# Expert outputs added up by the scattering DMA in two DRAM accumulators

### Which function is being tuned?

```python
# T = 1024 tokens of D = 256, E = 64 experts of M = 176, TOP_K = 6 of 3 groups of 8, CAPACITY C = 96
x = x + attention(layernorm(x))            # 32 heads of 64, linear attention, Wq Wk Wv Wo
x = x + cross_attention(layernorm(x), ctx) # 8 heads, softmax
def ffn(x):                                # of layernorm(x), then x + ffn
    scores = softmax(x @ gate_weight.T)
    topk_w, topk_i = top_k(scores where the token's 3 best groups are, 6)
    flat = topk_i.reshape(-1)
    pos = (place of each pair in its expert's queue)
    slot = flat * C + minimum(pos, C - 1)       # overflow shares the last slot
    tok = arange(T * K) // K
    buf = zeros((E * C, H)).at[slot].set(x[tok]).reshape(E, C, H)
    g = einsum('ech,emh->ecm', buf, Wg)
    u = einsum('ech,emh->ecm', buf, Wu)
    out = einsum('ecm,ehm->ech', silu(g) * u, Wd).reshape(E * C, H)
    yk = out[slot].reshape(T, K, H)
    y = sum(yk * topk_w[..., None], axis=1)
    shared = silu(x @ Sg.T) * (x @ Su.T) @ Sd.T
    return y + shared
```

### What does the change do?

`y_rows` becomes two accumulators of 1280 rows each: 1024 token rows, 64 overflow rows and 96 spare rows, with the rest unused. Even experts scatter into the first, odd ones into the second, and the indirect DMA adds to what stands in the row (`compute_op=ALU.add`). Slots without a token go to spare rows, one each, so that no row occurs twice in a scatter. A scatter waits until the one before it into the same accumulator has landed. At the end SyncE loads both accumulators and DVE adds them to `x_s`, two tiles at a time.

```diff
@@ -45,8 +45,8 @@
 MSP = MS // MH
 RING = 8
 PRING = 8
-YRING = 4
-Y_ROWS = T * TOPK
+SUMS = 2
+SUM_ROWS = 1280
 
 
 class Chain:
@@ -102,7 +102,7 @@
         ctx_rows = ctx_in.rearrange("b d n -> (b d) n")
         h_rows = nc.dram_tensor("h_rows", (T, D), F32, kind="Internal").ap()
         q_rows = nc.dram_tensor("q_rows", (T, D), F32, kind="Internal").ap()
-        y_rows = nc.dram_tensor("y_rows", (Y_ROWS + E, D), F32, kind="Internal").ap()
+        y_rows = nc.dram_tensor("y_rows", (SUMS * SUM_ROWS, D), F32, kind="Internal").ap()
 
         ps = ctx.enter_context(nc.psum_tensor("ps", [P, 8, BANK], F32))
 
@@ -113,10 +113,13 @@
         before_b = sb("before_b", [P, P], BF16)
         iota_e = sb("iota_e", [P, E])
         iota_c = sb("iota_c", [P, CAP])
-        zeros = sb("zeros", [P, TOPK * D // 2])
+        zeros = sb("zeros", [P, 5 * D])
         slot_is_own = sb("slot_is_own", [CAP, 1])
         slot_is_last = sb("slot_is_last", [CAP, 1])
         dst_base = sb("dst_base", [CAP, E])
+        sum_base = sb("sum_base", [CAP, E])
+        spare_row = sb("spare_row", [CAP, 1])
+        spare_own = sb("spare_own", [CAP, 1])
         pair_no = sb("pair_no", [P, TILES, TOPK])
         eps_t = sb("eps_t", [P, 1])
         bo_row = sb("bo_row", [1, D])
@@ -242,8 +246,7 @@
         heT = sb("heT", [MHP, 2, 2, CAP])
 
 
-        y_t = [sb(f"y_t{i}", [P, TOPK * D]) for i in range(YRING)]
-        ysum = sb("ysum", [P, 2, D])
+        y_t = sb("y_t", [P, SUMS, TILES, D])
         over_s = sb("over_s", [E, D])
 
         names = """bo_loaded ctx_loaded gate_loaded sgu_loaded sd_loaded
@@ -261,8 +264,8 @@
         wgu_loaded = [sem(f"wgu_loaded{i}") for i in range(RING)]
         wd_loaded = [sem(f"wd_loaded{i}") for i in range(RING)]
         gathered = [sem(f"gathered{i}") for i in range(RING)]
-        scattered = [sem(f"scattered{i}") for i in range(RING)]
-        y_loaded = [sem(f"y_loaded{i}") for i in range(YRING)]
+        added = [sem(f"added{a}") for a in range(SUMS)]
+        y_loaded = [sem(f"y_loaded{c}") for c in range(TILES // 2)]
         w_loaded = [sem(f"w_loaded{n}") for n in "qkvo"]
         q_stored = [sem(f"q_stored{b}") for b in range(B)]
         q_loaded = [sem(f"q_loaded{i}") for i in range(2)]
@@ -347,11 +350,9 @@
             sp.dma_start(sd_s[0:MH, :, :], sd_in).then_inc(s["sd_loaded"], 16)
 
             sp.wait_ge(s["zeros_ready"], 1)
-            for j in range(TILES):
-                for i in range(2):
-                    rows = P * TOPK // 2
-                    sp.dma_start(y_rows[(2 * j + i) * rows:(2 * j + i + 1) * rows, :].rearrange("(p k) n -> p (k n)", p=P),
-                                 zeros[:, :]).then_inc(s["y_zeroed"], 16)
+            for i in range(SUMS * SUM_ROWS // (5 * P)):
+                sp.dma_start(y_rows[5 * P * i:5 * P * (i + 1), :].rearrange("(p k) n -> p (k n)", p=P),
+                             zeros[:, :]).then_inc(s["y_zeroed"], 16)
 
             def load_expert(e):
                 at_least(sp, s["gu_made"], e - RING + 1)
@@ -400,21 +401,17 @@
             for e in range(RING, E):
                 load_expert(e)
 
-            for i in range(RING):
-                sp.wait_ge(scattered[i], 16 * TURNS)
-            sp.dma_start(over_s[:, :], y_rows[Y_ROWS:Y_ROWS + E, :]).then_inc(s["over_loaded"], 16)
-
-            def load_rows(j):
-                sp.dma_start(y_t[j % YRING][:, :], y_rows[j * P * TOPK:(j + 1) * P * TOPK, :].rearrange(
-                    "(p k) n -> p (k n)", k=TOPK)).then_inc(y_loaded[j % YRING], 16)
-
-            for j in range(YRING):
-                load_rows(j)
+            for a in range(SUMS):
+                sp.wait_ge(added[a], 16 * (E // SUMS))
+            sp.dma_start(over_s[:, :], y_rows[T:T + E, :]).then_inc(s["over_loaded"], 16)
+            for c in range(TILES // 2):
+                for a in range(SUMS):
+                    at = a * SUM_ROWS + 2 * c * P
+                    sp.dma_start(y_t[:, a, 2 * c:2 * c + 2, :], y_rows[at:at + 2 * P, :].rearrange(
+                        "(i p) n -> p i n", p=P)).then_inc(y_loaded[c], 16)
             for j in range(TILES):
                 sp.wait_ge(s["out_ready"], j + 1)
                 sp.dma_start(out[j * P:(j + 1) * P, :], x_s[:, j, :]).then_inc(s["out_stored"], 16)
-                if j + YRING < TILES:
-                    load_rows(j + YRING)
             sp.wait_ge(s["out_stored"], 16 * TILES)
 
         @block.gpsimd
@@ -458,10 +455,19 @@
             link(pool.memset(slot_is_last[:, :], 1.0))
             pool.affine_select(out=slot_is_last[:, :], in_=slot_is_last[:, :], compare_op=ALU.is_equal, fill=0.0,
                                base=-(CAP - 1), pattern=[[0, 1]], channel_multiplier=1).then_inc(s["consts"], 1)
-            link(pool.iota(dst_base[:, :], pattern=[[1, E]], base=Y_ROWS, channel_multiplier=0,
+            link(pool.iota(dst_base[:, :], pattern=[[1, E]], base=T, channel_multiplier=0,
                            allow_small_or_imprecise_dtypes=True))
-            pool.affine_select(out=dst_base[:, :], in_=dst_base[:, :], compare_op=ALU.is_equal, fill=0.0,
-                               base=-(CAP - 1), pattern=[[0, E]], channel_multiplier=1).then_inc(s["consts"], 1)
+            link(pool.affine_select(out=dst_base[:, :], in_=dst_base[:, :], compare_op=ALU.is_equal, fill=0.0,
+                                    base=-(CAP - 1), pattern=[[0, E]], channel_multiplier=1))
+            link(pool.iota(sum_base[:, :], pattern=[[0, E // SUMS], [SUM_ROWS, SUMS]], base=0, channel_multiplier=0,
+                           allow_small_or_imprecise_dtypes=True))
+            link(pool.affine_select(out=sum_base[:, :], in_=sum_base[:, :], compare_op=ALU.not_equal, fill=0.0,
+                                    base=-(CAP - 1), pattern=[[0, E]], channel_multiplier=1))
+            pool.tensor_tensor(dst_base[:, :], dst_base[:, :], sum_base[:, :], ALU.add).then_inc(s["consts"], 1)
+            link(pool.iota(spare_row[:, :], pattern=[[0, 1]], base=T + E, channel_multiplier=1,
+                           allow_small_or_imprecise_dtypes=True))
+            pool.affine_select(out=spare_own[:, :], in_=spare_row[:, :], compare_op=ALU.not_equal, fill=0.0,
+                               base=-(CAP - 1), pattern=[[0, 1]], channel_multiplier=1).then_inc(s["consts"], 1)
 
             pool.iota(pair_no[:, :, :], pattern=[[8 * P, TILES], [1, TOPK]], base=1, channel_multiplier=8,
                       allow_small_or_imprecise_dtypes=True).then_inc(s["consts"], 1)
@@ -544,12 +549,13 @@
 
             def scatter(e):
                 pool.wait_ge(s["oe_moved"], e + 1)
+
+                at_least(pool, added[e % SUMS], e // SUMS * 16)
                 pool.indirect_dma_start(y_rows, bass.IndirectOffsetOnAxis(ap=dst_row[:, e:e + 1], axis=0),
-                                        oe[:, e % RING, :], None,
-                                        bounds_check=y_bound, oob_is_err=False).then_inc(scattered[e % RING], 16)
+                                        oe[:, e % RING, :], None, compute_op=ALU.add).then_inc(added[e % SUMS], 16)
 
             pool.wait_ge(s["h_stored"], 16 * TILES)
-            pool.wait_ge(s["y_zeroed"], 32 * TILES)
+            pool.wait_ge(s["y_zeroed"], 16 * (SUMS * SUM_ROWS // (5 * P)))
             pool.wait_ge(s["tab_read"], 1)
             for e in range(RING):
                 gather(e)
@@ -744,7 +750,7 @@
 
             def move_oe(e):
                 act.wait_ge(s["oe_made"], e + 1)
-                at_least(act, scattered[e % RING], e // RING * 16)
+                at_least(act, added[e % SUMS], ((e - RING) // SUMS + 1) * 16)
                 nc.scalar.mul(oe[:, e % RING, :], ps[0:CAP, 4 + e % 2, 0:D], w_slot[:, e:e + 1]).then_inc(s["oe_moved"], 1)
 
             act.wait_ge(s["tab_read"], 1)
@@ -1034,10 +1040,11 @@
             link(nc.vector.tensor_scalar(pair_f[:, :], ps[0:CAP, TAB, 0:E], -1.0, None, ALU.add))
             link(nc.vector.tensor_scalar(pair_i[:, :], pair_f[:, :], 0.0, None, ALU.max))
             link(nc.vector.tensor_scalar(src_row[:, :], pair_i[:, :], 3, None, ALU.arith_shift_right))
-            link(nc.vector.scalar_tensor_tensor(out=row_f[:, :], in0=src_row[:, :], scalar=-2.0, in1=pair_f[:, :],
-                                                op0=ALU.mult, op1=ALU.add))
-            link(nc.vector.scalar_tensor_tensor(out=dst_row[:, :], in0=row_f[:, :], scalar=slot_is_own[:, 0:1],
-                                                in1=dst_base[:, :], op0=ALU.mult, op1=ALU.add))
+            link(nc.vector.tensor_scalar(filled[:, :], pair_f[:, :], 0.0, slot_is_own[:, 0:1], ALU.is_ge, ALU.mult))
+            link(nc.vector.scalar_tensor_tensor(out=row_f[:, :], in0=src_row[:, :], scalar=spare_row[:, 0:1], in1=filled[:, :],
+                                                op0=ALU.subtract, op1=ALU.mult))
+            link(nc.vector.scalar_tensor_tensor(out=dst_row[:, :], in0=row_f[:, :], scalar=spare_own[:, 0:1],
```

(19 more changed lines are left out.)

### Where does the old version spend its time?

One profiled execution on the slowest core, in us unless ns is written; L12 is line 12 of the kernel. 1 busy time (PEld: TensorE's weight loads), 2 busy tenths in 40 slices (PEclk: granted clock), 3 DMA queues, 4 the chain that ended last, 5 costly groups with the idle time before them and its releaser, 6 DMA issues.

```text
span 647.5 us, 10006 instructions
## 1 busy us (share of the span) xinstructions
PE 537.9 (83%) x3350; PEld 409.0 (63%) x3350; DVE 270.9 (42%) x626; ACT 245.4 (38%) x569; POOL 258.2 (40%) x243
## 2 busy tenths in 40 slices
PE   2999999999999999626768599876999999999540
PEld 1878878888888888515545466665666566666330
DVE  5233313331333043668787468811222222222188
ACT  2532443243334323068786323200444444444300
POOL 2730221021102100047886014464677777777300
PEclk9999999999999999956685679977999999999955
DMA  8289321002000000074410100001899999998293
GB/s 266 91 327 317 103 70 33 29 30 68 0 0 0 0 0 1 15 223 105 115 49 0 46 20 1 1 0 47 246 291 290 280 258 296 279 288 282 78 331 120
DMA packets 43576, 80.86 MB, mean 125 GB/s; under 512 B 5899, under 2 KB 19445, under 8 KB 43541
## 3 DMA queue, kind: packets, MB, share of 16 engines
q1 hardware_dynamic: 37397, 68.34, 33.9%
q0 software_dynamic: 6144, 12.08, 6.5%
HBM read 65.18 MB, written 15.73 MB: 125 GB/s over the span
## 4 chain that ended last, share of the span: by engine, by line
PE 63%; DVE 12%; DMA 10%; issue 6%; ACT 4%; POOL 3%; SPq 2%; DVEq 0%; POOLq 0%; ACTq 0%
PE ps L1102 25%; PE ps L1353 8%; DMA xe<-h_rows,src_row 7%; PE ps L1369 6%; PE ps L1148 5%; DVE ysum L1074 3%; PE ps L1135 3%; PE ps L1245 2%; PE ps L1296 2%; PE ps L1257 2%; DVE aT_lo L842 2%; PE ps L1380 2%; PE ps L1157 2%; PE ps L1345 2%; PE ps L1311 2%
## 5 line engine op out<-in xcount | busy, mean ns | idle before, releaser
L435 POOL TENSOR_TENSOR w_lo<-w_raw,w_hi 128x1024 fp32r<-128x1024 f32 x16 | 38.1, 2391 | 172.4 <-ACT w_hi L580 172.4
L1353 PE MATMUL ps<-wgu_s,xeT 128*96 128x352 f32 x256 | 87.9, 466 | 0.0
L541 POOL DMA_INDIRECT xe<-h_rows,src_row x64 | 62.5, 976 | 32.1 <-issue 13.4
L1047 DVE COPY xeT<-ps 128x192 f32<-128x192 f32 x64 | 22.9, 358 | 121.3 <-PE ps L1345 121.3
L547 POOL DMA_INDIRECT y_rows<-oe,dst_row x64 | 60.3, 942 | 25.0 <-ACT oe L748 14.9
L1369 PE MATMUL ps<-wd_s,heT 96*96 96x256 f32 x256 | 65.7, 380 | 0.0
L1353 PEld LDWEIGHTS ps<-wgu_s,xeT 128*96 128x96 f32 x256 | 42.2, 166 | 24.2 <-issue 1.1
L1102 PE MATMUL ps<-w_hi,xT_hi 128*128 128x512 f32 x128 | 53.6, 419 | 0.0
L1102 PE MATMUL ps<-w_hi,xT_lo 128*128 128x512 f32 x128 | 50.3, 393 | 0.0
L1102 PE MATMUL ps<-w_lo,xT_hi 128*128 128x512 f32 x128 | 50.0, 391 | 0.0
L1245 PE MATMUL ps<-ident,p_s 128*128 128x128 f32 x128 | 27.2, 351 | 25.6 <-DVE pT_s L908 16.1
(11 more groups left out here) (165 smaller groups left out, 1181.6 us busy)
## 6 DMA issues: line engine op xcount, KB each, us to landing
wgu_s<-in_wgu SPq DMA_DIRECT2D x64, 352.0 KB, 11.8
wd_s<-in_wd SPq DMA_DIRECT2D x64, 176.0 KB
y_rows<-zeros SPq DMA_DIRECT2D x16, 384.0 KB, 6.1
y_t<-y_rows SPq DMA_DIRECT2D x8, 768.0 KB, 5.2
k_raw<-in_ctx SPq DMA_DIRECT2D x24, 128.0 KB, 2.6
q_raw<-q_rows SPq DMA_DIRECT2D x24, 128.0 KB, 2.9
w_raw<-in_wq SPq DMA_DIRECT2D x4, 512.0 KB, 6.4
w_raw<-in_wk SPq DMA_DIRECT2D x4, 512.0 KB, 3.8
```

The source lines that it names most:

```text
L435: pool.tensor_tensor(w_lo[:, part, :], w_raw[:, part, :], w_hi[:, part, :].bitcast(F32), ALU.subtract).then_inc(s["w_lo_ready"], 1)
L541: pool.indirect_dma_start(xe[:, e % RING, :], None, h_rows, bass.IndirectOffsetOnAxis(ap=src_row[:, e:e + 1], axis=0), bounds_check=row_bo ...
L1047: nc.vector.tensor_copy(xeT[:, e % 2, :, :].rearrange("p k n -> p (k n)"), ps[:, 2, 0:KT * CAP]).then_inc(s["xeT_moved"], 1)
L1353: ins = pe.matmul(ps[0:CAP, e % 2, 0:2 * M], xeT[:, e % 2, k, :], wgu_s[:, e % RING, k * 2 * M:(k + 1) * 2 * M], start=(k == 0), stop=(k = ...
```

### How fast was the old version?

| | before |
|---|---|
| median of 3 runs | 648.94 us (648.25 to 652.45) |
| profiled execution, its own time | 649.25 us |
| its span | 647.5 us |
| PE busy | 537.9 us, 83% |
| DVE busy | 270.9 us, 42% |
| ACT busy | 245.4 us, 38% |
| POOL (GpSimd) busy | 258.2 us, 40% |
| mean granted clock of TensorE | 0.907 of full speed |
| moved by DMA | 80.86 MB, mean 125 GB/s |

### What happened to the run time?

Run time went up by 3.1%.

The changed kernel takes 671.09 us (median of 4 runs, 668.57 to 672.51) where the kernel before takes 650.7 us in the same session. The ratio is 1.0314 with a 95% interval of 1.028 to 1.0348: slower by 20 us. The prediction was 665 us, in a range of 634 to 705.

A forecast was written before the change was run, and what follows sets the result against it. The prediction took PE to pace the loop before, with DMA engines 96% busy, and the new landing wait to pace it after. Sum: 649 - 20 (tail) + 36 (loop) = 665 us, between 634 and 705.

The forecast's parts named there:

- The tail: After the loop: DVE's reductions go, eight wide adds of 0.69 us come; DVE ends near 624.6, not 645.3: 20 us gained.
- "PE sets the pace": Expert loop before the change: PE's matmuls cover 72.93 of 74.00 us, with scatters 2.44 us apart.
- The new wait: Expert loop: scatter e waits until scatter e-2 landed, 6.3 us under load, 3.15 per expert; 36 us lost.
- The pace of the last eight scatters: End of the loop, weight loads stopped: a landing of 4.2 us, so 8 x 2.1 us.
- The price of the adding: Scatters in the loop: adding must also read the row, affecting the landing; unpriced by any row, landing estimated at 6.3 us.
- The strongest way to the other side: Loop: landing falls to 5 us once DMA engines are not full; no loss, 629 us; faster by over 1%: 0.26.

### Why the sum was right and the loop was not

The main cause of the slowdown is GpSimd's instruction time. A scatter that adds takes GpSimd 1.44 us to issue where one that writes takes 0.94 us, and GpSimd, which also issues a gather of 0.99 us for every expert with a fixed gap of 0.30 us ahead of each of the two, sets the pace of the expert loop: 3.03 us per expert instead of 2.5. With four accumulators, so that no scatter waits for an earlier one, the kernel took 660.15 us with adding scatters and 630.96 us with plain ones. That is 29.2 us, and a memset of 0.53 us on GpSimd ahead of each plain scatter brought it back, 659.98 us, with nothing added by the DMA engines. The second cause is the wait for the scatter two experts back, at most 10.9 us, and about 8 us of these only because a scatter that adds also lands later. The Trainium skill (DMA: Bandwidth & Descriptors, SWDGE vs HWDGE vs iDMA) states that the descriptors of a DMA issued from GpSimd are computed in software by one of its cores, and that accumulating is possible only that way. The trace agrees as far as it goes: GpSimd is busy for each such DMA, 64 times 1.44 us, and the packets of its queue rise from 6144 to 10240 with the adding. How the 0.50 us arise inside the instruction no run here shows.

The prediction took the loop apart into steps, and they fared as follows.

- The tail. It forecast that DVE's reductions of 2.73 us go, that DVE's end comes 20 us earlier and that eight wide adds take 0.69 us each. Measured: DVE works 8.01 us instead of 27.46, each add takes 0.69 us, and the stretch behind the last scatter is 18.9 us shorter. Plain scatters with four accumulators, which keep the loop as it was, came out 20.3 us under the kernel before (630.96 against 651.23). Right.
- "PE sets the pace" of the loop before. Not while gathers ran. PE alone went from expert to expert in 2.38 us (its transposes at 600.67 and 603.05, once the gathers were done), but GpSimd's scatters started 2.53 us apart (499.21, 501.74), with no wait beyond the fixed gap, in each of the first 56 steps. The 2.44 us per scatter that the prediction took for PE's pace is a mean of these steps and of seven shorter ones of 1.73 us at the end. GpSimd was already the slower of the two, behind a lead of eight gathered experts. So the time added to its scatter was lost in full in each of these steps: with no wait for a landing they took 170.2 us with adding scatters and 141.4 us with plain ones. This was to be read from the trace before: 0.94 and 0.97 us of busy time, two instructions per expert, and the gap of 0.30 us.
- The new wait. The prediction put the loop's whole loss, 36 us, on the wait for the scatter two experts back, at half a landing of 6.3 us per expert. This is the step that failed. The landing fell to 4.6 us in the median, in a loop that asks less of the DMA engines (240 GB/s instead of 278); half of it is 2.3 us, below GpSimd's 3.03. Taking the wait away, by four accumulators in place of two, gave 671.09 - 660.15 = 10.9 us, not 36, and some 2 us of that arise ahead of the loop in the two profiles. The wait cost something only because some landings last up to 6.4 us, and because the last eight scatters, with no gathers between them, came 2.04 us apart instead of 1.71.
- The pace of the last eight scatters, 2.1 us by a landing of 4.2 us. The pace was met, by luck: they started 2.04 us apart, (650.13 - 635.83) / 7, and three pauses of about 0.9 us, the gap of 0.30 us included, are put down to a landing. But these landings took 3.3 to 3.6 us and not 4.2. Each scatter started 4.1 to 4.4 us after the one two before it, so some 0.8 us more lie between a landing and the start of the scatter that waits for it, which the sum had left out.
- The price of the adding. The prediction counted it only as a longer landing, and left out that the instruction that issues it could become longer. The longer landing is real, 4.6 us against 3.6 at the same pace, and worth about 8 us: with two accumulators, plain scatters and the memset on GpSimd the kernel took 662.67 us, 8.4 us less than the changed one. The instruction left out is worth 29.2 us.

The number was met by chance. The prediction had 3.15 us per expert from the wait alone; measured were 3.16 us over the first 56 steps ((635.83 - 459.14) / 56), of which 3.03 us are GpSimd's own instructions and gaps and only 0.12 us waits. So the forecast of 665 us met 671.09 us with the loop's loss at 36 us forecast and 37.6 us measured, for a reason that holds for 10.9 us of it. The sum as measured: about 20 us gained in the tail and its surroundings, 29.2 us lost to GpSimd's instruction, 10.9 us to the wait, which makes 20 us slower (each term is the difference of two runs in one chain, so they add up by construction). The strongest way to the other side, a landing that falls to 5 us, did come true in its condition (4.6 us) and still brought no gain, since it reckoned with a pace of 2.5 us that GpSimd could no longer keep.

The two limits also hide one another. With two accumulators a plain scatter gained 22.4 us (648.67 against 671.09), with four 29.2 us; the wait cost 10.9 us beside adding scatters and 17.7 us beside plain ones (648.67 - 630.96), whose faster loop meets it more often. Only a run with both limits gone showed what the new tail is worth.

### What carries over to other kernels?

When work moves from an engine with time to spare into the DMA, price the instruction that issues the DMA as well as its bytes and its landing: add up the issuing engine's instructions and the fixed gaps between them per round, and compare the sum with the round's length. An engine that is 75% busy in the profile can be the one that sets the pace if the rest is fixed gaps. Where two limits lie close together, take away both before you judge either, and put a measured amount of idle work back on the suspected engine: if that returns the time, the cause is shown.

### What did the runs show of the hardware?

- An indirect DMA that adds 96 rows of 1 KB in DRAM took GpSimd 1.44 us (1.40 us once the gathers had ended), one that writes them 0.94 us. Neither number changed with the count of accumulators.
- Its landing took longer than that of a plain one in the same place, with four accumulators: 4.6 us against 3.6 us in the median, and for the last scatters, with no other loads in flight, 3.3 us against 2.4 us at least. Some 0.5 us of each difference are the longer instruction. In the DMA engines' time the adding cost more: they were busy for 96% of the time at 254 GB/s with adding, 83% at 251 GB/s without.
- The landing under load follows the load: 6.5 us in the median at 278 GB/s in the kernel before, 4.6 us at 240 GB/s after. Plain scatters alone show it too: 3.6 us at 251 GB/s, when a memset on GpSimd had slowed the loop to 3.04 us per expert.
- The gap of 0.30 us ahead of an indirect DMA on GpSimd, when another one came before it, stood in all seven profiles, under labels that name an engine or a DMA as well as under "issue". A list of waits made of such gaps looks like waiting and is none.
